# A transformer block on eight cores: where the modulation rows, the expert products and the order of calls stand

**Profile.** The page is one execution under the profiler, slowest core; times in us unless marked ns, Lnnn a source line. Parts: engine busy times, 40 slices in busy tenths (PEclk is TensorE's granted clock), DMA queues, the critical chain, the costliest instruction groups (busy, mean ns, idle before and its releaser), DMA issues.

```text
span 153.6 us, 2513 instructions; the slowest of 8 cores (150.8 to 153.6 us)
## 1 busy us (share of the span) xinstructions
PE 146.3 (95%) x752; PEld 115.9 (75%) x752; DVE 122.8 (80%) x281; ACT 105.6 (69%) x248; POOL 81.6 (53%) x82
## 2 busy tenths in 40 slices
PE   7977999999999999999999999999999999999991
PEld 7742645346878888788889787888888988898890
DVE  1646689972999878979699869999697599988884
ACT  3203588694897695999879797899797959832220
POOL 2000252995942993998965994523335915474030
PEclk9969999899999899998899999999999999999998
DMA  5799999223020000800000000000000100000001
GB/s 112 153 215 280 289 258 323 83 71 70 0 68 0 0 0 6 262 11 0 4 4 0 2 0 0 4 0 0 0 0 0 41 0 0 0 2 4 34 0 68
DMA packets 7509, 9.09 MB, mean 59 GB/s; under 512 B 1092, under 2 KB 5702, under 8 KB 7496
## 3 DMA queue, kind: packets, MB, share of 16 engines
q1 hardware_dynamic: 7080, 8.93, 20.7%
q10 hardware_dynamic: 416, 0.00, 0.2%
HBM read 8.40 MB, written 0.53 MB: 58 GB/s over the span
## 4 chain that ended last, share of the span: by engine, by line
PE 85%; DVE 5%; DMA 4%; ACT 2%; issue 1%; SPq 1%; ACTq 0%
PE ps_sim L497 5%; PE ps_sim L500 5%; PE ps_sim L503 5%; PE ps_o L522 5%; PE ps_o L523 5%; PE ps_out L535 4%; PE ps_t L479 4%; DMA wmod_sb<-wmod 4%; PE ps_q L373 4%; PE ps_q L374 3%; PE ps_q L375 3%; PE ps_out L551 3%; PE ps_out L555 3%; PE ps_out L550 3%; PE ps_s L511 3%; PE ps_out L456 2%
## 5 line engine op out<-in xcount | busy, mean ns | idle before, releaser
L1685 POOL TENSOR_TENSOR ss_l<-ss,ss_h 128x512 fp32r<-128x512 f32 x15 | 20.2, 1344 | 24.1 <-ACT ss_h L779 24.1
L1685 POOL TENSOR_TENSOR o_l<-on,o_h 128x512 fp32r<-128x512 f32 x11 | 14.6, 1335 | 8.8 <-ACT o_h L779 7.7
L1310 DVE TENSOR_TENSOR on<-ps_o,rden 128x512 f32<-128x512 f32 x15 | 10.3, 684 | 5.0 <-ACT rden L878 4.4
L1130 DVE TENSOR_TENSOR p_l<-pr,p_h 128x512 fp32r<-128x512 f32 x15 | 14.0, 933 | 0.1
L497 PE MATMUL ps_sim<-q_h,k_h 128*128 128x512 f32 x32 | 13.8, 431 | 0.3 <-DVE ss L1284 0.2
L500 PE MATMUL ps_sim<-q_l,k_h 128*128 128x512 f32 x32 | 13.0, 408 | 0.0
L1263 DVE TENSOR_REDUCE qsum<-sq 128x4 f32<-128x512 f32 x16 | 10.8, 678 | 2.7 <-ACT sq L835 2.6
L1130 DVE TENSOR_TENSOR p_l<-ps_sim,p_h 128x512 fp32r<-128x512 f32 x16 | 10.9, 681 | 2.5 <-ACT p_h L779 2.5
L503 PE MATMUL ps_sim<-q_h,k_l 128*128 128x512 f32 x32 | 12.8, 399 | 0.0
L522 PE MATMUL ps_o<-p_h,v_h 128*128 128x512 f32 x30 | 12.3, 408 | 0.0
L1284 DVE TENSOR_TENSOR ss<-ps_sim,pr 128x512 f32<-128x512 f32 x16 | 10.9, 682 | 1.4 <-ACT pr L854 1.4
(11 more groups left out here) (265 smaller groups left out, 445.5 us busy)
## 6 DMA issues: line engine op xcount, KB each, us to landing
w_raw<-wq SPq DMA_DIRECT2D x4, 512.0 KB, 11.6
wo_raw<-wo SPq DMA_DIRECT2D x4, 512.0 KB, 11.9
wmod_sb<-wmod SPq DMA_DIRECT2D x2, 512.0 KB, 11.7
mod<-late_rows SPq DMA_DIRECT2D x2, 512.0 KB, 4.4
wmod_sb<-wmod SPq DMA_DIRECT2D x2, 256.0 KB, 5.0
out<-mlp SPq DMA_DIRECT2D x4, 128.0 KB, 1.7
xin<-x SPq DMA_DIRECT2D x2, 128.0 KB, 3.0
wkv_in<-wkv SPq DMA_DIRECT2D x1, 256.0 KB, 8.8
```

Of the source, the lines that this page charges most:

```text
L1130: return dve.tensor_tensor(o, a, b, ALU.subtract)
L1685: return pool.tensor_tensor(o, a, b, ALU.subtract)
```

**Starting point.**

| what | value |
| --- | --- |
| time, median of 3 (lowest to highest) | 154.76 us (154.74 to 155.22) |
| profiled execution, its own time | 155.4 us |
| its span, slowest core | 153.6 us |
| busy: TensorE / VectorE / ScalarE / GpSimd | 146.3 / 122.8 / 105.6 / 81.6 us |
| TensorE busy in 0 to 5, 5 to 10, 10 to 15, 15 to 20 us | 3.94, 3.70, 4.36, 4.77 us |
| granted TensorE clock in the same stretches | 1.00, 0.88, 0.78, 1.00 |
| TensorE busy in 20 to 145 us | 124.4 us |
| TensorE busy in 145 to 154 us | 5.17 us |
| the two scaled copies of the first tile, one after another | 0.64 us |

**Computes.**

```python
mod = (silu(c) @ wmod).reshape(16, 6, 1, 256)         # rows sa, ca, ga, sb, cb, gb
ga, gb = (2 * (g >= 0) - 1) * maximum(abs(g), 0.25)   # for g in (ga, gb)
h = layernorm(x) * (1 + ca) + sa                      # x: (16, 256, 256)
x = x + ga * attention(h)                             # own layernorm, 16 heads of 128, one shared k and v,
                                                      # l2-normed q and k, softmax, Wout, layernorm
h = layernorm(x) * (1 + cb) + sb
logits = h @ W_gate.T                                 # 8 experts, the best 2, softmax over them
moe = sum(softmax(top2)) * (h @ W_expert)             # one expert matrix for all
return x + gb * (relu(h @ W_up.T) @ W_down.T + moe)
```

**Change tried.**

- The lead loads the weights of `sa` third, ahead of the second token tile of x. The rows of ones are added before the weights come; 6 warm products stand in place of 11, and 4 more stand between the first and the second batch's modulation. The first tile's two scaled copies are made by ScalarE and VectorE, each with its own bank.
- The four late rows are made by one call of eight products with 32 output partitions each, each row of modulation in its own quarter of the output partitions (four column tiles). The one that is added to the scale is a bias of the copy out of PSUM.
- The expert products take plain fp32 operands; GpSimd multiplies the gate row gb of each batch into `W_down` and `W_expert` in place of splitting the three weights, so the closing multiplications by gb fall away. In the last tile the halves of `ht` and of the relu are made by ScalarE and VectorE side by side.
- The calls of all engines stand in another order (the first ones of TensorE are in the diff; some 200 moved lines are left out).

```diff
-SA, CA, GA, SB, CB, GB = range(MODS)
+SA, CA, GA, GB, CB, SB = range(MODS)
+QUAD = P // 4
+COLUMN = {GA: 0, SB: 1, CB: 0, GB: 1}
...
-WARM = 11
+WARM, LEAD_WARM = 6, 4
...
-        late = wmod_sb[1][0:B, :, :].rearrange("p c (r n) -> p (c r) n", n=D)
-        two, mag = (wmod_sb[0][0:B, k, :].rearrange("p (r n) -> p r n", n=D) for k in range(2))
+        late = wmod_sb[0][:, 0, 0:D]
+        two, mag = wmod_sb[0][0:2 * QUAD, 0, D:2 * D], wmod_sb[0][0:2 * QUAD, 1, 0:D]
...
             load_x(0)
             load_first(CA)
+            load_first(SA)
             load_x(1)
-            load_first(SA)
...
+            for b in range(B):
+                sp.dma_start(late_dram[b], late[b * (QUAD // B):P:QUAD, :]).then_inc(late_stored, 16)
+            sp.wait_ge(late_stored, 16 * B)
             for b in range(B):
                 sp.dma_start(mod[:, b, GA:MODS, :], late_dram[b].partition_broadcast(P)).then_inc(late_in[b], 16)
+            sp.wait_ge(out_done, NATIVE)
+            sp.wait_ge(wo_lo, HALVES * GROUPS)
+            for b in range(B):
+                sp.dma_start(weg_g[b][:, :, D:EG], wgate_t.rearrange("(c p) n -> p c n", p=P)).then_inc(gate_in, 16)
...
-                if m == CA:
-                    pe.wait_ge(row_done, 1)
-                    one_more(bank, P, True)
                 pe.wait_ge(wmod_first[m], 16)
                 for c in range(DC):
                     last = pe.matmul(bank, c_wide[:, c, 0, :], wmod_sb[0][:, c, m * D:(m + 1) * D], start=(m != CA and c == 0), stop=(c == DC - 1))
                 last.then_inc(mod_mm, 1)
...
-            def modulation_second():
-                pe.matmul(second_bank[:, :], c_wide[:, 0, 1, :], wmod_sb[0][:, 0, :], start=True, stop=False)
-                one_more(second_bank[:, CA * D:(CA + 1) * D], P, False)
-                pe.matmul(second_bank[:, :], c_wide[:, 1, 1, :], wmod_sb[0][:, 1, :], start=False, stop=True).then_inc(mod_mm, 1)
-
-            def modulation_late(m):
-
-                pe.wait_ge(wmod_in[m], 16)
-                if m == 1:
-                    pe.wait_ge(vl_done, 1)
-                    pe.wait_ge(kn_done, 1)
-                else:
-                    pe.wait_ge(mod_rows, 2)
-                pe.matmul(late_bank(m), c_wide[:, 0, :, 0], wmod_sb[m][:, 0, :], start=True, stop=False)
-                if m == 2:
-                    one_more(late_bank(m)[:, 0:D], B, False)
-                pe.matmul(late_bank(m), c_wide[:, 1, :, 0], wmod_sb[m][:, 1, :], start=False, stop=True).then_inc(mod_mm, 1)
+            def modulation_second(m):
+                cols = slice(m * D, (m + 1) * D)
+                for c in range(DC):
+                    last = pe.matmul(second_bank[:, cols], c_wide[:, c, 1, :], wmod_sb[0][:, c, cols], start=(m != CA and c == 0), stop=(c == DC - 1))
+                last.then_inc(mod_mm, 1)
...
+            def modulation_late():
+
+                pe.wait_ge(wmod_in[1], 16)
+                pe.wait_ge(wmod_in[2], 16)
+                pe.wait_ge(vl_done, 1)
+                pe.wait_ge(kn_done, 1)
+                c_pairs = c_wide[:, :, :, :].rearrange("p c b n -> p c (b n)")[:, :, 0:B * P:B * P // QUAD]
+                for c in range(DC):
+                    for r, m in enumerate((GA, GB, CB, SB)):
+                        w = wmod_sb[1 if m in (GA, SB) else 2][:, c, COLUMN[m] * D:(COLUMN[m] + 1) * D]
+                        last = pe.matmul(late_bank[r * QUAD:(r + 1) * QUAD, :], c_pairs[:, c, :], w, start=(c == 0), stop=(c == DC - 1))
+                last.then_inc(mod_mm, 1)
...
                 pe.wait_ge(lead[j], LEAD_ALL)
+                if j > 0:
+                    pe.wait_ge(xf_dve, 1)
                 for c in range(DC):
-                    last = pe.transpose(first_bank(j)[:, c, :], hx[:, j, c * P:(c + 1) * P], ident[:, :])
+                    last = pe.transpose(first_bank(j, c), hx[:, j, c * P:(c + 1) * P], ident[:, :])
                 last.then_inc(xt_tr, 1)
...
                 wide = w_raw[i][:, :].rearrange("p (c n) -> p c n", c=DC)
                 for c in range(DC):
+                    if i == 0 and c == 1:
+                        pe.wait_ge(xf_dve, 1)
                     last = pe.matmul(q_bank(i), xn_f[:, c, 0:P], wide[:, c, :], start=(c == 0), stop=(c == DC - 1))
                 last.then_inc(qproj_done, 1)
...
             def up(t):
                 if t == 0:
-                    pe.wait_ge(w2_lo, 1)
-                pe.wait_ge(hh_done, t + 1)
+                    pe.wait_ge(wup_in, 16)
+                pe.wait_ge(ht_done, t + 1)
+                if t == LAST:
+                    pe.wait_ge(ht_last, 1)
+                    pe.wait_ge(out_taken, TILES)
+                for m in range(DC):
+                    for c in range(DC):
+                        last = pe.matmul(up_bank(t, m), wup_w[:, c, m * P:(m + 1) * P], ht[:, c, :], start=(c == 0), stop=(c == DC - 1))
+                    if t == LAST or m == DC - 1:
+                        last.then_inc(up_done, 1)
+
+            def expert(t):
+
                 if t < LAST - 1:
-                    pe.wait_ge(hl_done, t + 1)
-                for m in range(DC):
-                    cols = slice(m * P, (m + 1) * P)
-                    for c in range(DC):
-                        pe.matmul(up_bank(t)[:, cols], wup_h[:, c, cols], ht_h[:, c, :], start=(c == 0), stop=False)
-                        pe.matmul(up_bank(t)[:, cols], wup_l[:, c, cols], ht_h[:, c, :], start=False, stop=False)
-                    if m == 0:
-                        pe.wait_ge(hl_done, t + 1)
-                    for c in range(DC):
-                        last = pe.matmul(up_bank(t)[:, cols], wup_h[:, c, cols], ht_l[:, c, :], start=False, stop=(c == DC - 1))
-                last.then_inc(up_done, 1)
-
-            def expert(t):
-
-                if t < LAST - 1:
-                    pe.wait_ge(rl_done, t + 1)
+                    pe.wait_ge(rt_done, t + 1)
+                if t % KT == 0:
+                    pe.wait_ge(w2_done, 2 * (t // KT) + 1)
                 if t == 0:
-                    pe.wait_ge(w2_lo, 2)
+                    pe.wait_ge(gate_in, 16 * B)
                 cols = slice(0, EG if t < LAST else D)
                 for c in range(DC):
-                    last = mm3(eg_bank(t)[:, cols], ht_h[:, c, :], ht_l[:, c, :], weg_h[:, c, cols], weg_l[:, c, cols], c == 0, c == DC - 1)
+                    last = pe.matmul(eg_bank(t)[:, cols], ht[:, c, :], weg_g[t // KT][:, c, cols], start=(c == 0), stop=(c == DC - 1))
                 last.then_inc(eg_done, 1)
 
             def last_logits(t):
 
                 pe.wait_ge(ex_done, t)
-                pe.wait_ge(hh_done, t + 1)
+                pe.wait_ge(ht_done, t + 1)
+                pe.wait_ge(ht_last, 1)
                 for c in range(DC):
-                    pe.matmul(logits_bank, ht_h[:, c, :], weg_h[:, c, D:EG], start=(c == 0), stop=False)
-                    pe.matmul(logits_bank, ht_h[:, c, :], weg_l[:, c, D:EG], start=False, stop=False)
-                pe.wait_ge(hl_done, t + 1)
-                for c in range(DC):
-                    last = pe.matmul(logits_bank, ht_l[:, c, :], weg_h[:, c, D:EG], start=False, stop=(c == DC - 1))
+                    last = pe.matmul(logits_bank, ht[:, c, :], weg_g[t // KT][:, c, D:EG], start=(c == 0), stop=(c == DC - 1))
                 last.then_inc(logits_done, 1)
...
             def shared(t):
-                pe.wait_ge(rh_done, t + 1)
+                pe.wait_ge(rt_done, t + 1)
                 if t < LAST - 1:
                     pe.wait_ge(ex_done, t + 1)
-                if t == 0:
-                    pe.wait_ge(w2_lo, 3)
+                if t % KT == 0:
+                    pe.wait_ge(w2_done, 2 * (t // KT) + 2)
                 for c in range(DC):
-                    pe.matmul(shared_bank(t), rt_h[:, c, :], wdn_h[:, c, :], start=(c == 0), stop=False)
-                    pe.matmul(shared_bank(t), rt_h[:, c, :], wdn_l[:, c, :], start=False, stop=False)
-                pe.wait_ge(rl_done, t + 1)
-                for c in range(DC):
-                    last = pe.matmul(shared_bank(t), rt_l[:, c, :], wdn_h[:, c, :], start=False, stop=(c == DC - 1))
+                    if t == LAST and c == 1:
+                        pe.wait_ge(rt_last, 1)
+                    last = pe.matmul(shared_bank(t), rt[:, c, :], wdn_g[t // KT][:, c, :], start=(c == 0), stop=(c == DC - 1))
                 last.then_inc(shared_done, 1)
...
+            def keep_warm(products):
+                for _ in range(products):
+                    pe.matmul(ps_t[:, 0:P], fones[:, :], fones[:, :], start=True, stop=True)
+
             pe.wait_ge(fones_done, 1)
-            for _ in range(WARM):
-                pe.matmul(ps_x[:, 0:P], fones[:, :], fones[:, :], start=True, stop=True)
+            keep_warm(WARM)
+            pe.wait_ge(row_done, 1)
+            one_more(ca_bank, P, True)
+            one_more(second_bank[:, CA * D:(CA + 1) * D], P, True)
```

(306 more changed lines are left out.)

378 lines of the change are left out of this document (160 added, 218 removed).

**Forecast.** TensorE was taken to bound the kernel from 20 to 145 us, a chain through loads, VectorE and ScalarE before and behind. Terms 0.7 + 2.7 + 0.6 + 1.2 = 5.2 us off, 0.3 us added: 149.9 us, range 147.8 to 152.4 us.

**Outcome.** The kernel now needs 3.5% less time.

The changed kernel takes 149.87 us (median), the kernel before 154.99 us in the same session: the ratio is 0.965, 95% interval 0.955 to 0.975. The ratio leaves out one execution of each kernel that was much slower than its others (164.67 and 158.64 us), and the medians are over all four. The profiled execution took 148.74 us; its slowest core's span is 146.9 us, against 153.6 us before. The one core at full clock before took 150.8 us; the median core after took 145.6 us, which is 5.2 us less.

The account below looks back on a forecast made before the run.

Parts of the forecast that it names:

- the late modulation rows: Two late calls on TensorE, 4.6 us: in column tiles with about half the overlap 1.9 us, so 2.7 us off.
- the way to a slower kernel: Column tiles do not overlap (0.8 us off) and TensorE waits 5 us in the middle: 156 us; slower had chance 0.05.
- TensorE is full from 20 to 145 us: Middle of the kernel: TensorE shows almost no wait, so only less TensorE work or a new wait moves the end.
- The new order of calls: Calls of the engines reordered: may open waits, 0.3 us added to the time.
- The lead: Start: shift row's weights loaded third gain about 0.7 us, scaled copies perhaps 0.2; after warm products' cost, 0.7 us off.
- a little: Start of the kernel: possible cost of fewer warm products and the four new ones, with no separate size given.
- Experts in plain fp32: Expert products: 0.2 to 0.3 us a tile, 0.6 us off where TensorE is full; about 1.2 us off in the last tile.
- The single sizes in the third tile: Last tile's experts: first product from 1.37 to about 0.9 us; the other two dearer by 0.1 us each.
- The sum: Whole kernel: 0.7 + 2.7 + 0.6 + 1.2 = 5.2 us off, then 0.3 us added for waits: 149.9 us.

**Why the prediction was right, and where its steps missed.**

The forecast was 149.9 us and the time is 149.87 us. That the two agree so closely is luck: the terms of the sum were off by 0.2 to 2.1 us each, and the misses cancel.

- **The main cause: the late modulation rows.** The two calls held TensorE for 4.24 us; as eight products in four column tiles they take 1.03 us, 3.2 us less. The forecast had 1.9 us for the call and 2.7 us off. The mechanism was right and the size too cautious: the forecast took half of a full overlap, on the ground that the two passes of a plain fp32 product follow one another, and the 1.03 us are what it had put down for a full one. With all eight products in one column tile (one quarter of the output partitions) the call took 3.60 us, and the middle of the kernel was 2.58 us longer, so 2.6 of the 3.2 us are the tiles running at once; most of the rest is the product with the row of ones, 0.51 us, which fell away. The Trainium skill, page "TensorE: Matmul & The Clock Gate", Part 3, under "Measured speedup vs the span model", gives 2.38 times for three column tiles; these runs agree that column tiles overlap and show 3.60 / 1.03 = 3.5 times for four. So the way to a slower kernel that the forecast named, column tiles that do not overlap and 5 us of waits in the middle, did not come: between 30 and 133 us the changed kernel shows no wait of TensorE on any core.
- **That TensorE is full from 20 to 145 us, so that every term arrives there.** This step failed in the old order. With the late rows alone in the kernel before, 3.2 us less work gave 2.0 us (115.98 to 113.96 us between the first scores and the last tile's statistics; 154.27 to 152.66 us in time). A wait of 1.36 us for VectorE came up exactly where the first late call had stood. A stretch without waits had been taken for a stretch bound by TensorE; it was bound by TensorE and, close behind, by VectorE.
- **The new order of calls, taken to cost 0.3 us.** It gains 1.8 us: with the calls of all engines back in the old order the median span is 147.4 us in place of 145.6 us, and the time 150.66 us in place of 149.87 us. It is 2.3 us in the middle less 0.5 us ahead of the first scores. About 1.2 us of it is, by estimate, the late rows' gain let through (3.2 less the 2.0 us that came out in the old order; in the new one all of the 2.57 us between one and four column tiles comes out). It is not one call: two of VectorE's calls moved in the kernel with the late rows alone shortened the stretch by 0.19 us only.
- **The lead, 0.7 us off.** The shift row's products do start 0.75 us sooner (median over the cores, 8.54 to 7.79 us), but the first q product only 0.23 us (13.88 to 13.65). The forecast had allowed "a little" for fewer warm products and for the four new ones, and nothing for the token tile that is now loaded later; that is the term that was mis-sized. Three things took the gain. With 6 warm products in place of 11 the two lead products take 1.7 to 2.1 us each on all cores, where before the scale row's took 1.13 us on every one; with 11 again both took 1.0 to 1.1 us on five of eight cores and the time stayed at 149.85 us, since the slowest core is what counts. The second token tile of x holds VectorE: 2.97 us on the slowest core. And the four new warm products, slow themselves, keep TensorE from the first tile: on core 1 it was ready at 12.49 us and taken up at 13.25 us. No run leaves them out, so what they cost in time is not shown. The first scores then come after another 8.20 us instead of 7.68, but that is the new order of calls and not the lead: with the changed lead and the old order it is 7.67 us. Both together leave nothing at the first scores (22.25 us before, 22.20 us after).
- **Experts in plain fp32, 0.6 us in the middle and 1.2 us at the end.** At the end it is 1.0 us (13.0 to 12.0 us from the last statistics). In the middle the changed kernel in the old order is only 0.3 us shorter than the kernel with the late rows alone, though the three products of two tiles take 1.2 us less TensorE time there (5.53 to 4.35 us, 0.59 us a tile where the forecast had 0.2 to 0.3): again a gain that the old order did not let through. No run has the plain experts alone; the 0.3 us compares two kernels that differ in the lead too, which lies ahead of the middle. The single sizes in the third tile were off too: the first product fell from 1.41 to 1.00 us (forecast 0.9), the second did not get dearer but went from 0.79 to 0.70 us.
- **The sum.** Late rows in the old order 2.0, order 1.8, experts 0.3 and 1.0, lead 0 to 0.2: 5.1 to 5.3 us, measured 5.12 us. These are differences of stretches of median cores, and the measured gain is known only to between 3.9 and 6.9 us by the interval of the ratio, so the agreement to 0.2 us proves nothing. The forecast had 2.7 for the late rows, -0.3 for the order, 0.6 and 1.2 for the experts and 0.7 for the lead.

**What to carry to other kernels.**

An engine that shows no wait may still stand beside another chain of almost the same length, as TensorE did here beside VectorE: before work is taken out of it, look at what would be waited for at the place where that work stood, and expect to reorder the calls of several engines to get the rest. Products with few output rows, like the late rows here, are worth spreading over column tiles. An earlier load on an eight-core kernel is worth only what the slowest core gets of it.

**What the runs showed of the hardware.**

- Four column tiles ran sixteen plain fp32 passes of 256 columns in 1.03 us, one column tile ran as many in 3.60 us. In the fast case neighbouring products went to different tiles, and in the slow one the two products of a row followed each other; the order of the products was not varied by itself.
- The same two lead products of 256 columns take 1.13 us or 2.08 us on different cores of one execution, with a granted clock of 1.00 in both stretches (5 to 10 us), behind the same 11 warm products. In the kernel before, also behind 11, the scale row's took 1.13 us on all eight cores; with 6 they took 2.08 us on all eight cores of the changed kernel, but 1.10 us on one core when the calls stood in the old order. The records' granted clock does not show this factor of two; that it is the step between 1.2 and 2.4 GHz is argued from the ratio, not shown. The Trainium skill, page "TensorE: Matmul & The Clock Gate", section "What's actually happening", says that the number of slow products at the start varies from run to run of one kernel; here it varies from core to core of one execution.
